# Graph attention: an earlier load of x, an earlier copy of q, and another order in the last pair

**Profile.** The page is one execution under the profiler, slowest core; times in us unless marked ns, Lnnn a source line. Parts: engine busy times, 40 slices in busy tenths (PEclk is TensorE's granted clock), DMA queues, the critical chain, the costliest instruction groups (busy, mean ns, idle before and its releaser), DMA issues.

```text
span 698.8 us, 13048 instructions
## 1 busy us (share of the span) xinstructions
PE 677.4 (97%) x4353; PEld 593.2 (85%) x4353; DVE 424.3 (61%) x1363; ACT 446.1 (64%) x1221; POOL 292.5 (42%) x522
## 2 busy tenths in 40 slices
PE   8996999999999999999999999999999999999995
PEld 7895897988979899797988979899797988979884
DVE  3534655757566576665757566576665757565575
ACT  3565766665757666766666757666666666757662
POOL 2132434426343353444426343353444426344662
PEclk9998999999999999999999999999999999999998
DMA  9994977886869868687886869868687886859412
GB/s 238 213 242 101 197 180 139 209 187 125 208 121 239 157 164 196 119 214 140 208 187 122 211 121 236 163 161 195 119 212 144 206 189 120 212 122 236 109 48 90
DMA packets 89652, 118.76 MB, mean 170 GB/s; under 512 B 46953, under 2 KB 64754, under 8 KB 89586
## 3 DMA queue, kind: packets, MB, share of 16 engines
q1 hardware_dynamic: 89104, 116.55, 74.9%
q10 hardware_dynamic: 482, 1.38, 0.7%
HBM read 29.82 MB, written 12.58 MB: 61 GB/s over the span
## 4 chain that ended last, share of the span: by engine, by line
PE 75%; ACT 8%; DVE 8%; issue 3%; DMA 3%; SPq 1%; POOL 1%; ACTq 1%; POOLq 0%; DVEq 0%
PE proj_bank L769 32%; PE ctx_bank L769 15%; PE score_bank L787 11%; PE turned_bank L800 10%; ACT probs L482 5%; PE proj_bank L814 4%; DVE xt_low L699 3%; PE ctx_bank L814 2%; DVE qk_flat L650 2%; ACT qk_flat L515 1%; ACT probs_t L491 1%; DMA x_raw<-in_x_dram 1%; DVE y_sb L663 1%; DVE probs L612 1%; DMA xt<-in_x_dram 1%
## 5 line engine op out<-in xcount | busy, mean ns | idle before, releaser
L410 POOL TENSOR_SCALAR probs<-probs,inv_col 128x256 f32<-128x256 f32 x384 | 185.5, 502 | 376.4 <-DVE inv_col L620 376.4
L482 ACT ACTIVATE probs<-probs,low_col 128x256 f32<-128x256 f32 x384 | 191.6, 501 | 145.1 <-DVE low_col L612 145.0
L612 DVE CUSTOM_DVE_ANT_0 probs<-score_bank,mask 128x256 f32<-128x256 f32 x384 | 139.2, 418 | 20.3 <-PE score_bank L787 20.3
L787 PE MATMUL score_bank<-qk_stack 128*128 128x256 f32 x768 | 109.8, 286 | 6.5 <-DVE low_col L612 6.5
L787 PEld LDWEIGHTS score_bank<-qk_stack 128*128 128x128 f32 x768 | 103.5, 190 | 14.9 <-DVE low_col L612 6.8
L491 ACT COPY probs_t<-turned_bank 128x512 f32<-128x512 f32 x192 | 101.8, 582 | 12.3 <-PE turned_bank L800 11.3
L650 DVE SCALAR_TENSOR_TENSOR qk_flat<-proj_bank,bias_cols,qk_flat 128x512 fp32r<-128x512 f32 x64 | 47.9, 748 | 90.0 <-ACT qk_flat L515 90.0
L800 PE MATMUL turned_bank<-ident,probs 128*128 128x128 f32 x768 | 100.0, 272 | 0.3 <-POOL probs L410 0.3
L800 PEld LDWEIGHTS turned_bank<-ident,probs 128*128 128x128 f32 x768 | 88.7, 140 | 8.9 <-POOL probs L410 1.2
L482 ACT ACTIVATION_READ_ACCUMULATOR probs<-probs,low_col 128x1 f32 x384 | 72.1, 188 | 0.0
L814 PE MATMUL proj_bank<-probs_t,v_sb 128*64 128x256 f32 x520 | 61.8, 383 | 2.2 <-DVE qk_flat L650 2.2
(11 more groups left out here) (117 smaller groups left out, 1184.5 us busy)
## 6 DMA issues: line engine op xcount, KB each, us to landing
qk_stack<-qk_flat SPq DMA_DIRECT2D x95, 384.0 KB, 4.3
qk_stack<-qk_flat SPq DMA_DIRECT2D x285, 128.0 KB, 4.1
x_raw<-in_x_dram SPq DMA_DIRECT2D x60, 192.0 KB, 4.9
y_sb<-in_x_dram SPq DMA_DIRECT2D x15, 768.0 KB, 5.4
out_dram<-y_sb SPq DMA_DIRECT2D x15, 768.0 KB, 3.6
adj_raw<-in_adj_dram SPq DMA_DIRECT2D x16, 128.0 KB, 5.7
xt<-in_x_dram SPq DMA_DIRECT2D x2, 384.0 KB, 5.4
x_raw<-in_x_dram SPq DMA_DIRECT2D x1, 768.0 KB, 6.0
```

What stands on the lines that cost most here:

```text
L410: nc.gpsimd.tensor_scalar(tile, tile, inv_col[:, at:at + 1], 1.0, ALU.mult, ALU.mult).then_inc(scaled, 1)
L482: nc.scalar.activation(tile, tile, ACT.Exp, bias=low_col[:, at:at + 1], scale=-1.0, accum_out=sum_col[:, at:at + 1]).then_inc(exp_done, 1)
L612: nc.vector.tensor_tensor_reduce(out=probs[:, u % 2, k], in0=score_bank[(2 * u + h) % 3][:, q * S:(q + 1) * S], in1=mask[:, i.par, (u % 2) ...
L787: mm = nc.tensor.matmul(banks[h][:, q * S:(q + 1) * S], qk_stack[:, c, h, 0, rows], qk_stack[:, c, h, part, keys], start=part == 1, stop=p ...
```

**Old kernel.**

| what | value |
|---|---|
| median of three runs | 701.48 us |
| the profiled execution's own time | 700.6 us |
| its span in the trace | 698.8 us |
| mean granted TensorE clock, share of full speed | 0.992 |
| TensorE matmul busy | 677.4 us (97%) |
| VectorE, ScalarE, GpSimd busy | 424.3, 446.1, 292.5 us |
| issue of the last weights (line 380) | 36.40 us |
| issue of pair 0's residual (line 325) | 37.04 us |
| first and last issue of pair 2's x (line 307) | 45.91 and 48.43 us |
| pair 2's x landed | 55.69 us |
| VectorE's last step before it transposes pair 2's x | 48.05 us, lasting 0.75 us |

**Task.**

```python
q, k, v = heads(x @ Wq + bq), heads(x @ Wk + bk), heads(x @ Wv + bv)
scores = einsum('bhqd,bhkd->bhqk', q, k) / sqrt(64)
probs = softmax(scores + where(adj, 0, -9e15), axis=-1)
ctx = einsum('bhqk,bhkd->bhqd', probs, v)          # heads joined again
out = layernorm(x + ctx @ Wf + bf)                 # no scale, no shift
```

**Change tried.** The sync engine issues the x of pair 2 behind pair 0's heads, ahead of the last weights, and the residual of pair 0 where that x was issued before. In turns 2 to 14 ScalarE copies q of unit 0 after the first two exponentials and the copy of the turned probabilities, ahead of the last two exponentials. For the last pair, the copy of the first graph's context stands ahead of the copy of the turned probabilities, TensorE finishes the output of the first graph before it multiplies the second graph's probabilities with v, and VectorE sums the first graph and takes its moments before the low part of the second graph's context.

```diff
@@ block.sync, turn @@
                 if i.n == 0:
-                    load_x(i.plus(2))
+                    load_resid(i)
@@ block.sync, head @@
             stack_heads(Pair(0), 2)
+            load_x(Pair(2))
 
             sp.wait_ge(w_ready[WK], 1)
             sp.dma_start(w_raw[WF], weights[WF]).then_inc(w_loaded[WF], 16)
-            load_resid(Pair(0))
             turns(turn)
@@ block.scalar, turn @@
                         copy_turned(i.plus(-1), UNITS - 1)
+                        if i.n + 1 < PAIRS:
+
+                            for piece in work(i, u, 1):
+                                take(*piece)
                     exps(i, u, range(done, TILES))
...
                     for at in (1, 2):
+                        if at == 1 and u == 0 and 1 < i.n < PAIRS - 1:
+                            continue
                         for piece in work(i, u, at):
                             take(*piece)
@@ block.scalar, end @@
             turns(turn)
+            last_context_high(0)
             copy_turned(Pair(PAIRS - 1), UNITS - 1)
-            for g in range(2):
-                last_context_high(g)
+            last_context_high(1)
@@ block.vector, end @@
             last_context_low(0)
+            for t in range(2):
+                last_y(t)
+            moments(last, range(2))
             last_context_low(1)
-            for g in range(2):
-                for t in (2 * g, 2 * g + 1):
-                    last_y(t)
-                moments(last, range(2 * g, 2 * g + 2))
-            for g in range(2):
-                normalise(last, range(2 * g, 2 * g + 2), g + 1)
+            for t in range(2, T):
+                last_y(t)
+            moments(last, range(2, T))
+            normalise(last, range(2), 1)
+            normalise(last, range(2, T), 2)
@@ block.tensor, end @@
+            pe.wait_ge(ctx_ready, last.count(C, C))
+            for t in range(2):
+                last_o(t, [C - 1])
             times_v(last, UNITS - 1, last_ctx_bank[1])
             for t in range(2, T):
                 last_o(t, [1])
-            for t in range(T):
-                if t % QT == 0:
-
-                    pe.wait_ge(ctx_ready, last.count(C, C + t // QT))
+            pe.wait_ge(ctx_ready, last.count(C, C + 1))
+            for t in range(2, T):
                 last_o(t, [C - 1])
```

**Outcome.** Change in run time: -2.2%.

| | before | after |
|---|---|---|
| median, us (four runs each) | 701.29 (700.90 to 701.58) | 685.76 (685.54 to 686.20) |
| ratio to before, 95% interval | | 0.978 (0.9763 to 0.9797) |
| span of the profiled execution, us | 698.8 | 683.8 |
| its TensorE busy time, us | 677.4 | 673.6 |
| its mean granted TensorE clock | 0.992 | 0.998 |

The kernel is 15.5 us faster. It was forecast 11.7 us faster (701.48 to 689.8), and the time lies 2.0 us under the range.

What follows compares the result with a forecast made beforehand. TensorE, busy for 97% of the span, was taken to bound the kernel. Gains of 6.5 + 1.95 + 3.2 + 0.4 = 12.05 us, less a little for new short waits, gave 689.8 us, range 687.8 to 693.0.

Steps and rivals of the forecast that it cites:

- the q term: Thirteen turns, TensorE waiting for VectorE's second half of q to empty a bank: 3.2 of 3.6 us gained.
- the whole 6.5 us stall in turn 0: Turn 0, TensorE waiting for VectorE's row minima: with pair 2's x loaded earlier, all 6.5 us go.
- slow matmuls behind the stall: Turn 0, eight score matmuls and nine projections after the stall: 1.12 + 0.83 = 1.95 us come back.
- new short waits: Place not named: a little of the summed 12.05 us gain comes back as waits, so 689.8 us.
- The tail: Kernel's end: first graph's sums begin earlier, second graph's context queues behind first graph's moments; estimated 0.4 us gained.
- The strongest way to the other side: Turn 1 opens with a longer wait than removed, later exponentials delay each turn: about 703.5 us; slower given 0.02.

**Why the prediction was right in direction and too small in size.**

The time fell from 701.29 to 685.76 us; 689.8 us was forecast, with 687.8 to 693.0 as the range. The kernel became faster for two main reasons, each undone alone on the chip. The x of pair 2 now lands before VectorE asks for it, so that a wait of 6.5 us in turn 0 is gone, and the slow matmuls behind it: with that x loaded late again the kernel took 694.57 us, 8.8 more than the changed kernel. And ScalarE's earlier copy of q empties a bank that TensorE had waited for in thirteen turns: with q of unit 0 copied behind all four exponentials again it took 692.08 us, 6.3 more. The last pair's order is the smallest part (686.84 us without it, 1.1 more). The three add up to 16.2 us where the change brought 15.5; the runs with x late alone spread over 1.9 us (693.41 to 695.31). In the two profiles the parts are 7.6, 6.4 and 0.8 us, and 0.2 us at the start.

**The step that failed is the size of the q term.** The prediction took thirteen waits of about 0.27 us from the list of TensorE's waits, 3.6 us in all, and counted 3.2 us as gained. The score groups of the two traces show 0.49 us gained in each of those turns, 6.37 us in all, and the kernel with q late confirms it with 6.3. The list counts idle time from the modelled end of the last matmul. Undisturbed, the next group would have started 0.17 us ahead of that end, and the groups behind the wait took another 0.05 us: 0.27 + 0.17 + 0.05 = 0.49. The 3.2 us missed here are most of the 4.0 us by which the forecast was off. The mechanism was right: TensorE waited for the bank that q held. When VectorE inverted the sums ahead of q's low part, so that GpSimd scaled the probabilities 1.2 us earlier while q stayed late, nothing changed (692.07 us, against 692.08). When q was copied ahead of one exponential instead of two, the gain was the same within 0.4 us (686.15 us): q had been about 0.44 us late, and one exponential takes about 0.5.

**That the whole 6.5 us stall in turn 0 would go** was right, and so was its path: TensorE waited for row minima, and VectorE, which makes them, for pair 2's x. The x had been expected near 46 us; it landed by 43.6, VectorE began to transpose it at 48.50 us without a wait, and the scores behind it started 6.67 us earlier.

**That slow matmuls behind the stall would give another 1.95 us** was right in kind, and 1.70 us came back. Before the change TensorE's granted clock fell to 0.50, the lower level of 1.2 GHz, while the engine stood still, and rose to 1.00 only at 62.5 us, 3.7 us after work had gone on; without the stall it was 1.00 there. The Trainium skill, page "TensorE: Matmul & The Clock Gate", section "What's actually happening", says that the half rate of 1.2 GHz is the default and that activity lifts it; these rows agree. With x late and matmuls put into the stall the clock stayed at 1.00, and the stretch from the scores behind it to the next score group took 6.04 us instead of 8.88. That kernel was still 2.0 us slower than the one with the stall left empty (696.56 us), because the matmuls put in held the scores back by another 4.92 us. The cost of the low clock was no fixed number: in the trace of before that stretch took 7.78 us, 1.7 more than 6.04, and with x late 2.8 more.

**That only little would come back as new short waits** held. There were two, together 0.8 us: TensorE's transposes in turn 0 waited for GpSimd (0.53 us more than before from start to start), and 0.25 us was lost between the first two score groups of turn 1. So turns 0 and 1 gained 6.67 + 1.70 - 0.53 - 0.25 = 7.6 us in the two profiles; the prediction had 8.45 less a little.

**The tail** was forecast at 0.4 us, an estimate without a row for its size, and gave 0.8 in the profiles. The second graph's context did queue behind the first graph's moments, but its sums did not any more: they had stood right behind those moments with no idle time, and now VectorE waits 0.89 us for TensorE ahead of them.

**The strongest way to the other side** was a longer wait at the start of turn 1, because the earlier x would push back pair 1's heads, and a delay of each turn by the later exponentials. Those heads were issued about a microsecond later (the first at 39.05 instead of 38.20 us), and no wait for them stands in the list; no turn was delayed, as each of turns 2 to 14 gained 0.49 us. The range itself was too narrow for a sum in which one term was read from a list that undercounts.

**What to carry to other kernels.**

What a wait of a pipelined engine costs is read from start to start, against the same step undisturbed. Here the rows of waits were a lower bound: 0.27 us listed cost 0.49, and 6.5 listed cost 6.67, so that many short waits were undercounted most. A load that one engine waits for can stall another two steps on, and here a TensorE stall of 6.5 us was paid twice, once as idle time and once as 1.7 to 2.8 us at half clock. If the order of one engine is unchanged, the shifts of its starts between two traces split a gain among its causes without a single further run.

**What the runs showed of the hardware that was not expected.**

The low clock after the stall outlasted it by different times though the stall was the same: work went on at 58.76 us and the clock rose at 62.5 in one execution, at 59.23 and 65.4 in another, 3.7 and 6.2 us. The Trainium skill, page "TensorE: Matmul & The Clock Gate", section "What's actually happening", says of a kernel's start that the same kernel shows a different number of slow matmuls from run to run; behind this stall these two traces show a spread of the same kind. The mean clock of whole runs points the same way: with x late, the runs at 0.992 took 693.41 and 694.13 us, those at 0.990 took 695.00 and 695.31.

A float32 matmul call on the identity with 128 columns stood in the trace as two matmuls of about 0.11 us each (52 calls put into the stall, 104 matmuls, 11.5 us), while a transpose of 128 columns, called eight times in a unit, stands as eight. The runs do not show why.
